# Turning the y2 tiles and the second half's norm tiles with transposing transfers instead of TensorE

**Trace summary.** One profiled execution on the slowest core, in us unless ns is written; L12 is line 12 of the kernel. 1 busy time (PEld: TensorE's weight loads), 2 busy tenths in 40 slices (PEclk: granted clock), 3 DMA queues, 4 the chain that ended last, 5 costly groups with the idle time before them and its releaser, 6 DMA issues.

```text
span 1130.0 us, 15916 instructions; the slowest of 8 cores (1125.5 to 1130.0 us)
## 1 busy us (share of the span) xinstructions
PE 1051.4 (93%) x5659; PEld 553.4 (49%) x5728; DVE 660.0 (58%) x666; ACT 367.0 (32%) x451; POOL 253.0 (22%) x433
## 2 busy tenths in 40 slices
PE   2699999999999999999999897489999999999996
PEld 1466666666665444454444443134444444444442
DVE  3165557555745888888888797775643364220022
ACT  4433333333333333332434332022441144113200
POOL 4221222212211323143222042122320132000000
PEclk9999999999999999999999999699999999999998
DMA  9846666655466789987998378634331232111011
GB/s 208 201 73 111 102 93 96 103 85 75 75 103 108 145 158 198 193 196 165 222 196 222 100 217 250 178 137 147 108 113 57 93 113 93 38 75 38 1 57 74
DMA packets 64909, 141.76 MB, mean 125 GB/s; under 512 B 5904, under 2 KB 22288, under 8 KB 64832
## 3 DMA queue, kind: packets, MB, share of 16 engines
q1 hardware_dynamic: 41792, 98.79, 28.4%
q0 software_dynamic: 23040, 41.95, 26.8%
HBM read 157.43 MB, written 25.23 MB: 162 GB/s over the span
## 4 chain that ended last, share of the span: by engine, by line
PE 82%; DVE 7%; DMA 4%; issue 4%; ACT 2%; POOL 2%; DVEq 0%; SPq 0%; POOLq 0%; ACTq 0%
PE G L661 50%; PE Op L716 15%; PE Hp L702 14%; DVE w2t L866 3%; DMA xs<-xin 2%; PE T L615 1%; DMA S<-w 1%; DMA S<-xo 1%; ACT Sb L1014 1%; DVE bnb L758 1%; PE Tb L642 1%; DVE bnb L759 1%; DVE S L832 0%; POOL chs L482 0%; DVE S L812 0%
## 5 line engine op out<-in xcount | busy, mean ns | idle before, releaser
L661 PE MATMUL G<-y1A,wb 128*128 128x347 bf16 (+2 forms) x1920 | 294.0, 314 | 0.7 <-ACT y1A L983 0.7
L661 PE MATMUL G<-y1B,wb 128*128 128x512 bf16 (+2 forms) x1317 | 278.4, 370 | 1.4
L716 PE MATMUL Op<-w2t,h 128*128 128x512 bf16 x1003 | 224.7, 383 | 23.7 <-DVE w2t L866 22.4
L661 PEld LDWEIGHTS G<-y1A,wb 128*128 128x128 bf16 x1920 | 187.1, 98 | 103.0 <-issue 2.6
L702 PE MATMUL Hp<-y2T,w1t 128*128 128x512 bf16 x1003 | 223.4, 381 | 2.0 <-ACT h L1096 0.9
L786 DVE TENSOR_TENSOR gb<-gb,v 128x2048 f32<-128x2048 f32 x64 | 146.7, 2293 | 127.4 <-ACT gb L1053 94.2
L661 PEld LDWEIGHTS G<-y1B,wb 128*128 128x128 bf16 x1344 | 131.1, 98 | 144.0
L716 PEld LDWEIGHTS Op<-w2t,h 128*128 128x128 bf16 x1024 | 100.8, 99 | 144.8 <-issue 27.8
L795 DVE TENSOR_TENSOR acc<-acc,gb 128x1040 f32<-128x1040 f32 (+1 forms) x128 | 158.0, 1234 | 18.4 <-DVE gb L786 5.9
L501 POOL DMA_DIRECT2D wb<-wg x160 | 88.1, 551 | 344.3 <-PE G L661 339.3
L702 PEld LDWEIGHTS Hp<-y2T,w1t 128*128 128x128 bf16 x1024 | 100.3, 98 | 121.3 <-issue 3.7
(11 more groups left out here) (69 smaller groups left out, 578.6 us busy)
## 6 DMA issues: line engine op xcount, KB each, us to landing
wb<-wg POOLq DMA_DIRECT2D x160, 256.0 KB, 5.4
HX<-w SPq DMA_DIRECT2D x38, 512.0 KB, 8.2
xs<-xin SPq DMA_DIRECT2D x17, 512.0 KB, 7.4
an_d<-an SPq DMA_DIRECT2D x16, 512.0 KB, 5.9
S<-xo SPq DMA_DIRECT2D x16, 512.0 KB, 4.0
S<-an_d SPq DMA_DIRECT2D x16, 512.0 KB, 5.4
x_d<-S SPq DMA_DIRECT2D x16, 512.0 KB, 2.6
S<-x_d SPq DMA_DIRECT2D x16, 512.0 KB, 3.3
```

What stands on the lines that cost most here:

```text
L661: t = e.matmul(G[g % 2][:, b * 512:b * 512 + n], wb[g % NW][:, ko * 128:(ko + 1) * 128], src[:, ko * w + c:ko * w + c + n], start=(ko == 0 ...
L716: t = e.matmul(Op[i % 2][:, oh * 512:(oh + 1) * 512], h[:, ko * 512 + sub * 128:ko * 512 + (sub + 1) * 128], w2t[:, ko * D + oh * 512:ko * ...
```

**Timings so far.**

| | us |
|---|---|
| median of 3 runs | 1131.99 (1131.42 to 1132.11) |
| the profiled execution's own time | 1131.59 |
| its span in the trace, slowest core | 1130.0 |
| spans of the eight cores | 1125.5 to 1130.0 |
| PE busy | 1051.4 (93%) |
| VectorE (DVE) busy | 660.0 (58%) |
| ScalarE (ACT) busy | 367.0 (32%) |
| GpSimd (POOL) busy | 253.0 (22%) |
| DMA queue of plain hardware transfers | 28.4% of 16 engines |
| DMA queue of GpSimd's transfers | 26.8% of 16 engines |
| chain that ended last | PE 82%, DVE 7%, DMA 4%, issue 4%, ACT 2%, POOL 2% |

**Reference program.**

```python
# attention part, on xn = layernorm(x)
v = einsum('bld,ed->ble', xn, value_W)
stacked = stack([v] + [roll(v, -s, axis=1) for s in (-32, -16, -4, -1, 1, 4, 16, 32)], axis=2)
gates = sigmoid(einsum('bld,ed->ble', xn, gate_W)).reshape(B, L, 9, D)
out = sum(stacked * gates, axis=2)
x = x + layernorm(layernorm(out) * gamma + beta)
# feed-forward part, on y2 = layernorm(x), four sequences of 2048 tokens
h = einsum('bsd,hd->bsh', y2, W1) + scale * einsum('bsd,bhd->bsh', y2, m1) + b1   # m1, m2: products of
h = gelu(h)                                                                       # rows 1 to 16 of y2
out = einsum('bsh,oh->bso', h, W2) + scale * einsum('bsh,boh->bso', h, m2) + b2
x = x + layernorm(out)
```

**Modification.** ScalarE issues, from its own queue, one transposing transfer for each of the second half's norm tiles (l1_turn) and for each of the y2 tiles 1 to 16 (y2_turn). PE's eight transposes and ScalarE's copy out of PSUM are gone for them. New semaphores s_lt and s_yt count the landings, and whatever waited for the transposes or the copies waits for them. Tile 0 of y2 (the 16 tokens for the rank-one part), the first half's norm tiles and the acc tiles are still turned by PE.

```diff
--- before.py
+++ after.py
@@ -85,17 +85,16 @@
         if g == 84:
             f["accL", 0] = len(f)
             f["accL", 1] = len(f)
-        for i in range(10, 18):
-            if l1_group(i) == g:
-                f["l1", i] = len(f)
-        for j in range(5):
-            if y2_group(j) == g:
-                f["y2", j] = len(f)
+        if y2_group(0) == g:
+            f["y2", 0] = len(f)
     f["acc", 15, 0] = len(f)
     f["acc", 15, 1] = len(f)
-    for j in range(5, 17):
-        f["y2", j] = len(f)
     return f
+
+
+def yt(j):
+
+    return 16 * ((j + 1) // 2)
 
 
 F = fill_table()
@@ -151,6 +150,8 @@
         s_y1c = sem("s_y1c")
         s_tf = sem("s_tf")
         s_te = sem("s_te")
+        s_lt = [sem(f"s_lt_{i}") for i in range(2)]
+        s_yt = [sem(f"s_yt_{i}") for i in range(2)]
         s_gmm = sem("s_gmm")
         s_gev = sem("s_gev")
         s_mul = sem("s_mul")
@@ -279,7 +280,11 @@
                     e.wait_ge(s_st[0], 64)
                     e.wait_ge(s_st[1], 64)
                 elif i <= 4:
-                    e.wait_ge(s_tf, F["y2", (j - 2) if i < 4 else 4] + 1)
+                    p = j - 2 if i < 4 else 4
+                    if p == 0:
+                        e.wait_ge(s_tf, F["y2", 0] + 1)
+                    else:
+                        e.wait_ge(s_yt[p % 2], yt(p))
                 else:
                     if i == 5:
                         e.wait_ge(s_w2u, 31)
@@ -301,7 +306,7 @@
                     e.wait_ge(s_x1[p % 2], 16 * (p // 2 + 1))
                     e.wait_ge(s_y2, p + 2)
                 elif i >= 5:
-                    e.wait_ge(s_tf, F["y2", j - 1] + 1)
+                    e.wait_ge(s_yt[(j - 1) % 2], yt(j - 1))
                 e.dma_start(S[cx_of(j)][:, :], xo_d.ap()[i * 128:(i + 1) * 128, :]).then_inc(s_cx[i % 2], 16)
 
             def store_x1(i):
@@ -326,7 +331,7 @@
 
             def load_w2(i):
                 if i == 0:
-                    e.wait_ge(s_tf, F["y2", 3] + 1)
+                    e.wait_ge(s_yt[1], yt(3))
                 elif i == 1:
                     e.wait_ge(s_x1[0], 32)
                     e.wait_ge(s_y2, 4)
@@ -634,15 +639,6 @@
                                     S[3][0:16, ko * 128:(ko + 1) * 128], id_f[0:16, 0:16])
                 t.then_inc(s_tf, 1)
 
-            def fill_y2(j):
-                f = F["y2", j]
-                e.wait_ge(s_y2, j + 1)
-                bank_free(f)
-                for ko in range(KO):
-                    t = e.transpose(Tb[tbank(f)][:, ko * 128:(ko + 1) * 128],
-                                    Sb[ca_of(j)][:, ko * 128:(ko + 1) * 128], id_b[:, :])
-                t.then_inc(s_tf, 1)
-
             def group(g):
                 half, kk = g // 80, g % 10
                 src, w = (y1A, WA) if half == 0 else (y1B, WB)
@@ -669,7 +665,8 @@
                 if g == 0:
                     e.wait_ge(s_te, F["l1", 9] + 1)
                 if g == 80:
-                    e.wait_ge(s_te, F["l1", 17] + 1)
+                    e.wait_ge(s_lt[0], 64)
+                    e.wait_ge(s_lt[1], 64)
                     e.wait_ge(s_y1c, 1)
                 group(g)
                 for dgi in range(15):
@@ -679,21 +676,16 @@
                 if g == 84:
                     fill_accL(0)
                     fill_accL(1)
-                for i in range(10, 18):
-                    if g == l1_group(i):
-                        fill_l1(i)
                 if g == y2_group(0):
                     fill_y2L()
-                for j in range(1, 5):
-                    if g == y2_group(j):
-                        fill_y2(j)
 
             def hidden(b, mg):
                 m = b * 32 + mg
                 if b == 0 and mg % 8 == 0:
                     e.wait_ge(s_w1u, mg + 8)
                 if mg == 0:
-                    e.wait_ge(s_te, F["y2", 4 * b + 4] + 1)
+                    e.wait_ge(s_yt[0], yt(4 * b + 4))
+                    e.wait_ge(s_yt[1], yt(4 * b + 3))
                 if m == 0:
                     e.wait_ge(s_gev, 159)
                 elif m >= 3:
@@ -725,28 +717,15 @@
                     fill_acc(15, 0)
                 if mg == 3:
                     fill_acc(15, 1)
-            fill_y2(5)
             for sub in range(4):
                 output(0, sub, 0)
-                if sub >= 1:
-                    fill_y2(5 + sub)
                 output(0, sub, 1)
-            for b in (1, 2):
+            for b in range(1, 4):
                 for mg in range(32):
                     hidden(b, mg)
-                    if mg in (13, 21, 29):
-                        fill_y2(4 * b + 5 + (mg - 13) // 8)
-                output(b, 0, 0)
-                output(b, 0, 1)
-                fill_y2(4 * b + 8)
-                for sub in range(1, 4):
+                for sub in range(4):
                     output(b, sub, 0)
                     output(b, sub, 1)
-            for mg in range(32):
-                hidden(3, mg)
-            for sub in range(4):
-                output(3, sub, 0)
-                output(3, sub, 1)
 
 
         def vector_prog(e):
@@ -842,7 +821,8 @@
                 if i == 0:
                     e.wait_ge(s_te, F["y2", 0] + 1)
                     e.wait_ge(s_gmm, 80)
-                    e.wait_ge(s_tf, F["l1", 17] + 1)
+                    e.wait_ge(s_lt[0], 64)
+                    e.wait_ge(s_lt[1], 64)
                     e.wait_ge(s_y1c, 1)
                 if ko == 0:
                     e.wait_ge(s_e[j % 2], 16 * (j // 2 + 1))
@@ -967,19 +947,23 @@
                 n = 16 if i == 9 else 128
                 st = l1s[i % 4]
                 e.wait_ge(s_l1r, i + 1)
-                if i >= 2:
+                if 2 <= i < 12:
                     e.wait_ge(s_tf, F["l1", i - 2] + 1)
+                elif i >= 12:
+                    e.wait_ge(s_lt[i % 2], 16 * ((i - 10) // 2))
                 e.activation(xnb[i % 2][0:n, :], xs[i % 4][0:n, :], AF.Identity, bias=st[0:n, 4:5],
                              scale=st[0:n, 2:3]).then_inc(s_l1n, 1)
+
+            def l1_turn(i):
+                e.wait_ge(s_l1n, i + 1)
+                e.dma_start_transpose(_ap(y1B, 64 + (i - 10) * 128, [[KO * WB, 128], [WB, KO], [1, 128]]),
+                                      xnb[i % 2][:, :]).then_inc(s_lt[i % 2], 16)
 
             def l1_evict(i):
                 f = F["l1", i]
                 n = 16 if i == 9 else 128
                 e.wait_ge(s_tf, f + 1)
-                if i < 10:
-                    dst = _ap(y1A, i * 128, [[KO * WA, 128], [WA, KO], [1, n]])
-                else:
-                    dst = _ap(y1B, 64 + (i - 10) * 128, [[KO * WB, 128], [WB, KO], [1, n]])
+                dst = _ap(y1A, i * 128, [[KO * WA, 128], [WA, KO], [1, n]])
                 e.copy(dst, _ap(Tb[f % 2], 0, [[1024, 128], [128, KO], [1, n]])).then_inc(s_te, 1)
 
             def acc_evict(dgi, hb):
@@ -1014,16 +998,15 @@
                 e.activation(Sb[ca_of(j)][:, :], S[cx_of(j)][:, :], AF.Identity, bias=st[:, 12:13],
                              scale=st[:, 10:11]).then_inc(s_y2, 1)
 
-            def y2_evict(j):
-                f = F["y2", j]
+            def y2_turn(j):
                 i = j - 1
-                e.wait_ge(s_tf, f + 1)
+                e.wait_ge(s_y2, j + 1)
                 if j == 5:
                     e.wait_ge(s_w2u, 30)
                 if 8 <= i:
                     e.wait_ge(s_hmm, 32 * (i // 4 - 1))
-                e.copy(_ap(y2T[(i // 4) % 2], (i % 4) * 128, [[KO * 512, 128], [512, KO], [1, 128]]),
-                       _ap(Tb[tbank(f)], 0, [[1024, 128], [128, KO], [1, 128]])).then_inc(s_te, 1)
+                e.dma_start_transpose(_ap(y2T[(i // 4) % 2], (i % 4) * 128, [[KO * 512, 128], [512, KO], [1, 128]]),
+                                      Sb[ca_of(j)][:, :]).then_inc(s_yt[j % 2], 16)
 
             def evict(g):
                 half, kk, dgi = g // 80, g % 10, g // 10
@@ -1079,12 +1062,12 @@
                     accL_evict(1)
                 for i in range(10, 18):
                     if g == l1_group(i):
-                        l1_evict(i)
+                        l1_turn(i)
                 if g == y2_group(0):
                     y2L_evict()
                 for j in range(1, 5):
                     if g == y2_group(j):
-                        y2_evict(j)
+                        y2_turn(j)
 
             def gelu(b, mg):
                 m = b * 32 + mg
@@ -1110,11 +1093,11 @@
                     acc_evict(15, 1)
                 if mg == 27:
                     y2(5)
-            y2_evict(5)
+            y2_turn(5)
             for sub in range(3):
                 y2(6 + sub)
                 out_norm(sub)
-                y2_evict(6 + sub)
+                y2_turn(6 + sub)
             for b in (1, 2):
                 for mg in range(32):
                     gelu(b, mg)
@@ -1123,9 +1106,9 @@
                     if mg in (12, 20, 28):
                         y2(4 * b + 5 + (mg - 12) // 8)
```

(4 more changed lines are left out.)

**Predicted.** PE, 93% of the span and 82% of the chain that ended last, was taken as the pace, except VectorE's chain in the first output stage. Savings 6.0 + 5.2 + 1.0 + 1.4 = 13.6 us gave 1118.4 us, range 1108 to 1133.

**After the run.** Run time went down by 0.77%.

The changed kernel is faster: the ratio to the kernel before is 0.9923 (95% interval 0.9909 to 0.9936), about 8.7 us off 1131.7. Its runs took 1121.69, 1122.74 and 1125.58 us; in a fourth the cores of one die ran at a lower granted clock and it took 1267.29 us, and such executions, of any kernel, are left out of the ratios and of all other times here.

The account below looks back on a forecast made before the run.

Parts of the forecast that it names:

- 6.2 us for eight fills: Second and third block: six fills among hidden matmuls give 5.2 us, two between output matmuls about 0.5 us each.
- The 0.87 us: Hidden matmuls of tokens 512 to 1535: gap from 805.62 to 806.49, taken as the cost of each of six fills.
- Twelve fills at 0.5 us: Gates: removing 8 norm and 4 y2 fills from PE, 0.5 us each, gives 6.0 us.
- The first output stage: VectorE's chain keeps the beat; tile 8 lands at 780, so the next hidden matmuls, at 781.28 before, save 1.4 us.
- ScalarE's issue: Replaces ScalarE's copy of 1.01 us; ScalarE idles 2.3 us before each first-half sigmoid, so nothing was counted.
- The landing of 6 us: First output stage: transfer estimated to land 6 us after issue, from page medians of 2.6 to 8.2 us.
- The danger named: First output stage: 15 us transfers delay three xo loads, hidden matmuls wait 9 us more, about 1139 us; slower overall 0.17.
- eight groups: Gates: eight groups lie between the last of these turns and its reader, which should hide a landing.
- the gates' 6.0: Gates: the 6.0 us from twelve fills (8 norm, 4 y2) taken out of PE's stream.

**Why the prediction was right, and where it was wrong.**

**The main cause.** The kernel is faster because PE no longer turns the y2 tiles made during the second and third block. PE has no other wait there, and each fill among the hidden matmuls held it for a whole microsecond: a hidden stage with three fills took 58.38 us, without them 55.26 us. With only those eight tiles turned by transfers the ratio was 0.9924 (0.9903 to 0.9946), as much as with all 24 (0.9923); with only those turned in the gates it was 1.0. The forecast had this mechanism, at 6.2 us for eight fills (three of 0.87 us in each of two hidden stages and one of 0.5 us behind an output tile); the stages give 1.04 us for each of the six and 0.45 for the two, 7.1 us, the greater part of the 8.7 measured. The 0.87 us was the gap between the modelled end of one matmul and the start of the next, and adjoining matmuls overlap by about 0.17 us in the trace when nothing stands between them. Of the 1.04 us, 0.43 is no transposing: PE, which takes its list in order, waited so long for ScalarE to finish the tile.

**The gates.** Twelve fills at 0.5 us were to give 6.0 us. PE did gain most of it: the first half of the gates shrank from a mean of 301.6 to 297.8 us, the second from 288.9 to 287.1 on five of eight cores. The step that failed was to carry those 6 us to the end. With the gates' tiles alone by transfers, the ratio was 1.0 (0.9988 to 1.0013). The traces show two ways in which the gain went.

First, on every core PE comes earlier to the turning of the last acc tile, on which the building of w2t waits. PE waits there about 3.1 us as before, and then runs at the lower of its two clock levels more often: 16 hidden matmuls between the two halves took 3.62 us on five of eight cores before and 5.2 to 5.3 on three, and after the change 4.8 to 6.2 us on all eight. Two cores of the kernel before, core 0 and then core 4:

```profile
635.82 0.63 PE L615 MATMUL T<-id_f,acc 128*128 128x128 f32 x4 [3.11 <-DVE acc L795]
636.28 3.62 PE L702 MATMUL Hp<-y2T,w1t 128*128 128x512 bf16 x16
...
637.55 5.30 PE L702 MATMUL Hp<-y2T,w1t 128*128 128x512 bf16 x16
```

Windows of a core of the changed kernel (busy time of PE first, granted clock before the last two numbers):

```profile
630.00:634.00 4.00, 1.51 (x8) 0.49 (x5) 3.72 (x3) 2.42 (x3) 0.00 (x0) 1.00 0.43 131
634.00:638.00 4.00, 3.37 (x11) 1.55 (x12) 1.56 (x2) 0.59 (x1) 0.00 (x0) 0.63 0.34 106
```

The granted clock is 1.00 while PE is busy 1.51 of 4 us, and 0.63 right after, between the levels of 1.2 GHz (0.5) and 2.4 GHz (1.0). Of 5.2 us gained at the first hidden matmuls, 3.1 were left when the output matmuls began; 1.6 of the 2.1 lost lie between the two halves of that turning (4.6 us apart before in the mean, 6.2 after). Turning the tile behind the fourth and fifth hidden chunk, so that PE hardly waits, brought the output matmuls of the mean core 3.8 us forward. That is more than was lost, since the wait of 3.1 us was there before the change too; the kernel before was not tried with this edit.

Second, some cores, not always the same ones, lose 0.4 to 10 us in the second half of the gates. The DMA engines are nearly full there (the eight cores' mean share from 490 to 570 us was 0.91 to 0.95 before the change and 0.96 to 0.98 after it), and the transposing transfers, which land after 3.1 us in the later stages, take 9 to 20 us. SyncE's in-order list stands still for them, and loads of W1 come late; VectorE, ScalarE and PE wait in turn (on the changed kernel's slowest core 6.8, 5.5 and 1.9 us at the longest). When SyncE came to these waits five to eight gate groups later, PE's waits in the gates fell to 0.2 us with all 24 transfers, but the time only by 0.8 us, inside the intervals. With the gates' transfers alone the same edit left the ratio at 0.9988 (0.9972 to 1.0005), and on one core VectorE waited 14.2 us while loads of W1 took up to 28.7 us to land. So SyncE's list is one cause of the late loads and slow loads are another, and their shares were not separated. VectorE's waits for W1 also reached 6.6 us in all when no transposing transfer ran in that stretch, against 2.2 us before the change, so what part the transfers have in slow loads stays open. The effect on the time is plainer, because the time counts the slowest core. In the mean of the timed executions it was 2.0 us behind the mean core before the change (1131.1 against 1129.1, 31 executions) and 3.0 us after it (1121.8 against 1118.7, three). With the gates' transfers alone it was 5.0 us behind (1131.0 against 1126.1, nine), with tiles 9 to 16 alone 1.5 (1122.9 against 1121.3, two). Both edits together, the later turning of the acc tile and the later waits of SyncE, took the changed kernel's ratio from 0.9923 to 0.989, with intervals that just overlap: no run brought the gates' gain back clear of noise, so this half of the account is read from traces and not shown by the time.

**The first output stage.** The forecast took VectorE's chain for the pace there, allowed 6 us from tile 8 to its landing and gave 1.4 us (its own times, 781.28 and 780, give 1.3); the stage from the wait for w2t to the second block's hidden matmuls gained 1.1. The pace was right, the number in part luck. The transfer itself took 3.4 us from its issue to the first reader, on all eight cores, and not 6; but ScalarE issued it 2.35 us after the tile was ready, because its program puts the previous output's normalization first. Together that is 5.8 us. Issuing the transfer ahead of that normalization was not tried; as an estimate from these rows it would take up to 2.35 us off the wait. PE waits 0.9 to 3.8 us for this last landing, and on six of eight cores its clock is lower for the first microseconds after that, which costs up to 2.8 us of the next stage (55.25 us at full clock, 56.8 to 58.0 on those six). No term of the forecast stood for it. With tiles 5 to 8 turned by PE again the time was the same (ratio 0.9914) and that stage took 55.25 us on all eight cores.

**ScalarE and the landing.** The forecast counted nothing for ScalarE's issue. That was right in the gates where nothing else was late: on cores whose loads came in time PE has no wait in the second half. It left out ScalarE's order in the first output stage, as said above. The landing of 6 us was estimated from the medians of plain transfers over the whole span; the transposing ones took 3.1 us where the DMA engines have room and 9 to 20 where they have almost none. The danger named, a landing of 15 us in the first output stage, did not occur there (its price of 1139 us does not follow from its terms either: three late loads of 5 us and a wait of 9 us on top of 1118.4 make about 1142). Landings of that length occurred in the gates, where eight groups were said to hide them. They did hide them from the reader of the tile, not from the queue that waits for them in order.

**The sum.** For the mean core: 5.2 at the gates, 2.1 given back before the output matmuls, then 1.1, 1.8 and 4.0 in the stages behind, 10.0 us. The distance between the mean and the slowest core grew by about 1 us, which leads to about 9; measured were 8.7, against 13.6 forecast. The sign was right, and so was the largest part, the fills behind the gates; the term that failed was the gates' 6.0, of which the time shows nothing that can be measured.

**What to carry to other kernels.**

Time taken from PE is worth its full length only where PE is the pace up to the next meeting point; ask for each piece which wait ends last behind it, and whether the slowest core is the one that gains. A transfer that replaces work on an engine wants its landing time read in the stage where it runs, and every in-order queue that waits for it counts as a reader. Look too at what stands ahead of the issue in the issuing engine's program: here 2.35 us of other work, where the transfer took 3.4. Before moving 24 tiles, move the eight whose stage has PE unbroken and the DMA engines a third busy: here they gave all that the time shows.

**What the runs showed of the hardware.**

- How long a transposing transfer of a 128x1024 bf16 tile within SBUF (256 KB) took to land went with how busy the DMA engines were. In the changed kernel, over all eight cores:

| issued, us | DMA share around it | landing, us |
|---|---|---|
| 102 to 313 | 0.64 to 0.75 | 5.1 to 10.6 |
| 427 to 545 | 0.91 to 0.97 | 9.3 to 20.1 |
| 597 to 606 | 0.63 to 0.77 | 5.5 to 7.3 |
| 712 to 956 | 0.36 to 0.40 | 3.0 to 4.4 |

- Over all kernels with such transfers the landings were 3.0 to 5.2 us in the last of these stretches and 8.7 to 25.3 in the second. The issue took ScalarE's queue 1.23 to 2.75 us.
- Such a transfer's packets held the engines longer for each byte: 4.4% of 16 engines for 6.29 MB against 28.7% for 98.79 MB of plain hardware transfers, 2.4 times the share for each MB. The Trainium skill, Advanced Engine Details and Errata, "X-Bar Transpose (TRN2)", says that such transfers are as fast as regular ones and expects 350 to 400 GB/s for each core. The times here differ: 256 KB in 3.1 us, beside 512 KB in 3.3 us for the plain stores of x1. The measurement decides, for transfers of this size.
- After a wait of 3.1 us PE's granted clock fell in some cores and not in others, with the same wait and the same work: on three of eight before the change and on all eight after it. Where the tile was turned later, so that PE waited 0.8 us at most, the eight matmuls between the halves took 1.89 us on all eight cores, the time at the full clock. What decides whether the clock falls after the longer wait was not found.
